# Cross-attention over 12,544 keys, fused with self-attention and experts: projection products dealt 7, 5 or 2 to a head slot, key additions in the slot of their product, bias rows for the drain loaded in step 23

**Trace summary.** How to read it: one execution, slowest core, us unless ns; L and a number is a source line. 1 busy time by engine, 2 the same in 40 slices (tenths; PEclk the granted TensorE clock), 3 DMA queues, 4 the chain that set the end, 5 groups by cost and what they waited for, 6 DMA issues and landing times.

```text
span 1306.8 us, 26039 instructions
## 1 busy us (share of the span) xinstructions
PE 1202.0 (92%) x8728; PEld 933.0 (71%) x8728; DVE 962.9 (74%) x1697; ACT 795.7 (61%) x1771; POOL 761.5 (58%) x1070
## 2 busy tenths in 40 slices
PE   5689999999999999999999999999998769989998
PEld 4567777777777777777777777777776544568886
DVE  3667777777787777877777777778776751479998
ACT  3456666666666666666666666666665631457875
POOL 5987877778777787777787777877772000000000
PEclk9899999999999999999999999999998889999999
DMA  8036665566755567655667555675544599639991
GB/s 273 18 83 153 177 170 156 155 167 162 201 144 157 151 159 201 162 155 157 173 163 186 154 148 161 162 202 148 161 119 107 138 391 344 273 132 360 362 363 47
DMA packets 133250, 238.27 MB, mean 182 GB/s; under 512 B 18176, under 2 KB 45312, under 8 KB 132736
## 3 DMA queue, kind: packets, MB, share of 16 engines
q1 hardware_dynamic: 133120, 236.62, 61.7%
HBM read 142.43 MB, written 17.04 MB: 122 GB/s over the span
## 4 chain that ended last, share of the span: by engine, by line
PE 61%; DVE 18%; issue 7%; ACT 6%; POOL 4%; SPq 2%; DMA 2%; POOLq 0%; DVEq 0%; ACTq 0%
PE ps L1250 20%; PE ps L1148 11%; DVE small L972 8%; PE ps L1308 8%; PE ps L1272 6%; PE ps L1340 3%; PE ps L1420 2%; PE ps L1423 2%; ACT p L739 2%; PE ps L1426 2%; ACT kb L658 2%; SPq L307 1%; DVE kb L951 1%; DVE small L974 1%; PE ps L1441 1%
## 5 line engine op out<-in xcount | busy, mean ns | idle before, releaser
L1250 PE MATMUL ps<-w_text,cx_blocks 128*128 128x512 f32 x2016 | 544.8, 400 | 39.6 <-DVE v_second L963 11.3
L1250 PEld LDWEIGHTS ps<-w_text,cx_blocks 128*128 128x128 f32 x2016 | 373.4, 190 | 135.8 <-issue 60.4
L739 ACT ACTIVATE p<-ps,small 128x512 f32<-128x512 f32 (+2 forms) x400 | 271.2, 678 | 318.1 <-DVE small L974 317.8
L972 DVE TENSOR_REDUCE small<-ps 128x1 f32<-128x512 f32 (+2 forms) x400 | 270.3, 676 | 194.4 <-PE ps L1272 190.0
L1148 PE MATMUL ps<-ident,p 128*128 128x128 f32 x1584 | 240.4, 274 | 3.1 <-DVE pt L994 2.8
L1148 PEld LDWEIGHTS ps<-ident,p 128*128 128x128 f32 x1584 | 198.1, 141 | 55.1 <-issue 5.4
L1272 PE MATMUL ps<-k_stack,q_stack 96*128 96x512 f32 (+1 forms) x400 | 192.9, 482 | 8.7 <-DMA k_stack<-kt_hi 4.4
L554 POOL TENSOR_TENSOR cx_blocks<-cx_sum,cx_blocks 128x256 fp32r<-128x256 f32 x192 | 151.5, 789 | 15.1
L994 DVE COPY pt<-ps 128x512 f32<-128x512 f32 (+1 forms) x200 | 135.0, 675 | 2.1 <-PE ps L1148 1.8
L974 DVE TENSOR_TENSOR small<-small 128x1 f32<-128x1 f32 x400 | 126.1, 315 | 13.7
L552 POOL TENSOR_TENSOR cx_blocks<-cx_sum,small 128x256 fp32r<-128x256 f32 x192 | 121.2, 631 | 19.7 <-PE ps L1250 12.2
(11 more groups left out here) (211 smaller groups left out, 1875.4 us busy)
## 6 DMA issues: line engine op xcount, KB each, us to landing
expert<-experts SPq DMA_DIRECT2D x34, 1536.0 KB, 8.7
k_stack<-kt_hi SPq DMA_DIRECT2D x384, 128.0 KB, 2.4
cx<-ctx_t SPq DMA_DIRECT2D x49, 512.0 KB, 4.2
k_stack<-kt_lo SPq DMA_DIRECT2D x192, 128.0 KB, 2.4
codes<-codes SPq DMA_DIRECT2D x64, 256.0 KB, 4.2
code_scale<-code_scales SPq DMA_DIRECT2D x256, 64.0 KB, 3.5
scaled<-codes SPq DMA_DIRECT2D x64, 256.0 KB, 4.3
weight_q<-scaled SPq DMA_DIRECT2D x1, 4096.0 KB, 14.0
```

The lines of the kernel that those rows point to most:

```text
L739: eng.activation(pb[:, lo:hi], ps_s[h % NS][:, lo:hi], exp, bias=nm[1 - par][:, h:h + 1], accum_out=ls[1 - par][:, h:h + 1]).then_inc(e_ex ...
L972: eng.tensor_reduce(ngm[:, h:h + 1], ps_s[h % NS][:, lo:hi], AX.X, ALU.max, negate=True).then_inc(e_gm, 1)
L1250: last = eng.matmul(ps_a[(p + i + 1) % 2][:, :], blk[:, i, a, c * P:(c + 1) * P], w_t[:, i, w, c * D:(c + 1) * D], start=(i in FRESH and c ...
```

**Starting point.**

- median of 3 runs: 1307.75 us (1307.54 to 1310.04)
- the profiled execution's own time: 1308.5 us
- its span in the profile: 1306.8 us
- granted TensorE clock, mean over the span: 0.984 of 2.4 GHz
- TensorE (PE) busy: 1202.0 us, 92%
- VectorE (DVE) busy: 962.9 us, 74%
- ScalarE (ACT) busy: 795.7 us, 61%
- GpSimd (POOL) busy: 761.5 us, 58%
- share of the chain of waits: PE, DVE, issue, ACT, POOL: 61%, 18%, 7%, 6%, 4%

**Computes.**

```python
def xattn(x, context):            # NH = 16 heads of HD = 32, DIM = 512
    ctx_img = context[:, :257]
    ctx_txt = context[:, 257:]
    q = rms_norm(x @ q_w + q_b, norm_q_w)              # 128 rows
    k = rms_norm(ctx_txt @ k_w + k_b, norm_k_w)
    v = ctx_txt @ v_w + v_b
    k_img = rms_norm(ctx_img @ k_img_w + k_img_b, norm_k_img_w)
    v_img = ctx_img @ v_img_w + v_img_b
    out = attention(q, k, v) + attention(q, k_img, v_img)
    return out @ o_w + o_b

x = x + xattn(layernorm(x), ctx_2048)
x = x + self_attention(layernorm(x))                   # 16 heads of 128
x = x + experts(layernorm(x))                          # top 4 of 32, two shared
```

**Change tried.**

- The 42 products of a pair are dealt 7, 7, 7, 2, 5, 7, 5, 2 over the slots 0 to 7 and 7, 5, 7, 2, 5, 7, 7, 2 over the slots 8 to 15, in place of 5 or 6 in each.
- The transposes of the four key tiles move from slots 4, 5, 7, 10 to slots 4, 6, 7, 9, and stand after the first two or three products of their slot.
- The bias additions of the key tiles stand in the slot in which their product ends (slots 0, 1 and 7 of each half instead of 1, 2 and 8), those of the values in slots 5 and 6 instead of 6 and 7. The squares, the scaling and the high and low splits of the keys move accordingly.
- The transposed probabilities are stored by VectorE for six heads (0, 1, 7, 8, 10, 15) and by ScalarE for ten, in place of eight each.
- The rows `o_b`, `v_b`, `v_img_b` for the end of the cross-attention are loaded at the end of step 23 instead of the beginning of step 24, and the four operations of VectorE that scale the image part and add rows go from slots 2, 4, 6, 8 to 8, 9, 13, 15 of step 24.

```diff
--- before.py
+++ after.py
@@ -267,7 +267,16 @@
 
             return (loop or 1 <= s < NG), (loop or s + 1 < NG), (loop or 1 <= s <= NG), (loop or s >= 2)
 
-        KT_SLOTS, KT_HIGH = (4, 5, 7, 10), (5, 6, 8, 10)
+        NPROD = NPOS * 3 * CD
+        PROD = ((0, 7, 14, 21, 23, 28, 35, 40, NPROD), (0, 7, 12, 19, 21, 26, 33, 40, NPROD))
+        KT_SLOTS, KT_AFTER = (4, 6, 7, 9), (2, 2, 2, 3)
+        KT_HIGH, KT_LOW = (5, 6, 7, 9), (5, 6, 8, 9)
+        BY_DVE = (0, 1, 7, 8, 10, 15)
+        BY_ACT = tuple(h for h in range(NH) if h not in BY_DVE)
+
+        def stored(by, g, h):
+
+            return g * len(by) + sum(x <= h for x in by)
 
         def mask(s, loop):
 
...
@@ -350,11 +359,6 @@
                     else:
                         eng.wait_ge(e_qk, (s - 1) * NH)
                     stack(1, not loop and s == 1, s * (2 * NPOS) if nxt else None)
-                if not loop and s == NG - 1:
-                    for b in range(2):
-                        eng.wait_ge(e_cs[b], 16 * (NW // 2))
-                    for i, n in enumerate(["o_b", "v_b", "v_img_b"]):
...
+                if not loop and s == NG - 2:
+                    for b in range(2):
+                        eng.wait_ge(e_cs[b], 16 * (NW // 2))
+                    for i, n in enumerate(["o_b", "v_b", "v_img_b"]):
+                        eng.dma_start(o_rows[:, i, :], rows_of(t[n])).then_inc(e_orows, 16)
 
             steps(eng, step)
 
...
@@ -581,8 +590,8 @@
                     key_norm(s, 3, 1)
                 if nxt:
                     split_first(1)
+                    split(1, 2, sum_y[:, :, :], 2)
                     key_norm(s + 1, 0, 1)
-                    split(1, 2, sum_y[:, :, :], 2)
                 scale_codes(s * W_STEP - (W_FIRST * W_STEP - 1), (m + 1) % 2, loop)
                 if not loop and s == 0:
                     eng.wait_ge(e_wlo, NPOS + 1)
...
@@ -704,49 +713,76 @@
                     image()
                 if not loop and s == 1:
                     eng.wait_ge(e_wlo, NPOS + 1)
-                for h in range(NH // 2 if (not loop and s == 0) else 0, NH):
-                    p, k = h // (NH // 2) - 1, h % (NH // 2)
+                def store(h):
+
                     gp, hp = (g, h - 3) if h >= 3 else (g - 1, h - 3 + NH)
-                    if hp % 2 == 1 and ((score and h >= 3) or (end and h < 3)):
+                    if hp in BY_ACT and ((score and h >= 3) or (end and h < 3)):
                         eng.wait_ge(e_pt, gp * NH + hp + 1)
                         if loop or s >= 2 or hp >= NPT:
                             eng.wait_ge(e_pv, gp * (NH // HC) + (hp - NPT) // HC + 1)
                         n = P * (IT if (not loop and gp == 0) else GT)
                         eng.activation(pt_sb[hp % NPT][:, 0:n], ps_pt[hp % 2][:, 0:n], copy).then_inc(e_pta, 1)
-                    if cur and h in KT_HIGH:
-                        if h == KT_HIGH[0]:
-                            for e in e_stk:
-                                eng.wait_ge(e, s * (16 * NST * HC))
-                        keys_high(s, KT_HIGH.index(h), 1)
...
-                        eng.wait_ge(e_nm, g * NH + h + 1)
-                        if loop or g > 0 or h >= NP:
-                            eng.wait_ge(e_pt, g * NH + h + 1 - NP)
-                        pb = p_sb[h % NP]
-                        if not loop and s == 2:
-                            eng.activation(pb[:, 0:1], zero_col, copy).then_inc(e_mask, 1)
-                        eng.activation(pb[:, lo:hi], ps_s[h % NS][:, lo:hi], exp,
-                                                  bias=nm[1 - par][:, h:h + 1], accum_out=ls[1 - par][:, h:h + 1]).then_inc(e_exp, 1)
-                    if cur and h in (2, 4, 9):
-                        scale_keys(s, (2, 4, 9).index(h) + 1, 1)
-                    if nxt and h == 13:
-                        scale_keys(s + 1, 0, 1)
-                    if end and h == 5:
+
+                def store_product(p, i):
+
+                    dst, done = ((u2_sb, e_u2), (p5_sb, e_p5))[i - 2]
+                    eng.wait_ge(e_pp, s * (2 * NPOS) + (NPOS * p + i + 1))
+                    if loop or s > 0:
+                        eng.wait_ge(e_v, s * GT + (2 * p + GT))
+                    eng.activation(dst[:, :], ps_a[(p + i + 1) % 2][:, :], copy).then_inc(done, 1)
+
+                def exponential(h):
+
+                    eng.wait_ge(e_nm, g * NH + h + 1)
+                    if loop or g > 0 or h >= NP:
+                        eng.wait_ge(e_pt, g * NH + h + 1 - NP)
+                    pb = p_sb[h % NP]
+                    if not loop and s == 2:
+                        eng.activation(pb[:, 0:1], zero_col, copy).then_inc(e_mask, 1)
+                    eng.activation(pb[:, lo:hi], ps_s[h % NS][:, lo:hi], exp,
+                                              bias=nm[1 - par][:, h:h + 1], accum_out=ls[1 - par][:, h:h + 1]).then_inc(e_exp, 1)
+
+                for h in range(NH // 2 if (not loop and s == 0) else 0, NH):
+                    if cur and h == KT_HIGH[0]:
+                        for e in e_stk:
+                            eng.wait_ge(e, s * (16 * NST * HC))
+                        keys_high(s, 0, 1)
+                    if end and h == 4:
                         eng.wait_ge(e_pv, (s - 2) * (NH // HC) + NH // HC)
                         if loop or s > 2:
                             eng.wait_ge(e_ot, (s - 2))
                         eng.activation(ot_sb[:, :], ps_o[:, :], copy).then_inc(e_oc, 1)
+                    if (cur and h == 3) or (nxt and h == 11):
+                        store_product(h // 8 - 1, 2)
+                    if nxt and h == 13:
+                        store_product(0, 3)
+                    if cur and h == 2:
+                        square_keys(s, 2, 1)
+                    if h not in (8, 9):
+                        store(h)
+                    if cur and h == 0:
+                        square_keys(s, 1, 1)
+                    if cur and h == KT_HIGH[1]:
+                        keys_high(s, 1, 1)
+                    if cur and h == KT_HIGH[3]:
+                        keys_high(s, 3, 1)
+                    if score:
+                        exponential(h)
+                    if cur and h in (1, 3):
+                        scale_keys(s, (h + 1) // 2, 1)
+                    if cur and h == 4:
+                        store_product(-1, 3)
+                    if cur and h == 7:
+                        square_keys(s, 3, 1)
+                        keys_high(s, 2, 1)
+                    if cur and h == 8:
+                        scale_keys(s, 3, 1)
+                    if h in (8, 9):
+                        store(h)
+                    if nxt and h == 10:
+                        square_keys(s + 1, 0, 1)
+                    if nxt and h == 14:
+                        scale_keys(s + 1, 0, 1)
                 if score:
...
@@ -904,13 +940,13 @@
 
             def image_part(h):
 
-                if h == 2:
+                if h == 8:
                     eng.wait_ge(e_orows, 48)
                     chain(eng.reciprocal(rl, l_st[0]))
-                if h == 4:
+                if h == 9:
                     chain(eng.tensor_tensor(by_head(o_st[0]), by_head(o_st[0]), rl.unsqueeze(2).broadcast_to((P, NH, HD)), ALU.mult))
-                if h in (6, 8):
-                    chain(eng.tensor_tensor(o_st[0][:, :], o_st[0][:, :], o_rows[:, h // 2 - 2, :], ALU.add))
+                if h in (13, 15):
+                    chain(eng.tensor_tensor(o_st[0][:, :], o_st[0][:, :], o_rows[:, (h - 11) // 2, :], ALU.add))
 
             def step(eng, s, m, loop=False):
                 cur, nxt, score, end = parts(s, loop)
...
@@ -947,7 +983,7 @@
 
                     j = 3 if p == -1 else 1
                     done(p, 6)
-                    eng.wait_ge(e_kt, s * GT + (2 if j == 3 else 0))
+                    eng.wait_ge(e_kt, s * GT + (2 if j == 3 else GT))
                     eng.tensor_tensor(kb[KB_OF[j]][:, :], bank(p, 6), k_bias[1][:, :], ALU.add).then_inc(e_kb, 1)
 
                 def values(p, k):
...
+                        eng.wait_ge(e_pt, gp * NH + hp + 1)
+                        if loop or s >= 2 or hp >= NPT:
+                            eng.wait_ge(e_pv, gp * (NH // HC) + (hp - NPT) // HC + 1)
+                        n = P * (IT if (not loop and gp == 0) else GT)
+                        eng.tensor_copy(pt_sb[hp % NPT][:, 0:n], ps_pt[hp % 2][:, 0:n]).then_inc(e_pte, 1)
+
                 for h in range(NH // 2 if (not loop and s == 0) else 0, NH):
-                    if not loop and s == NG - 1:
-                        image_part(h)
                     if score:
 
                         old = nm_init if (not loop and s in (1, 2)) else nm[par]
@@ -972,26 +1016,29 @@
                         eng.tensor_reduce(ngm[:, h:h + 1], ps_s[h % NS][:, lo:hi], AX.X, ALU.max, negate=True).then_inc(e_gm, 1)
                         eng.wait_ge(e_gm, g * NH + h + 1)
```

(84 more changed lines are left out.)

**Predicted.** TensorE was taken to set the pace between the image part and the drain. Savings of 34 (waits) + 7 (step 24) + 3 (last key stacking) = 44 us gave 1307.75 - 44 = 1264 us, range 1254 to 1286.

**Effect.** Run time went down by 4.4%.

The changed kernel took 1251.66 us (median of 4 runs, 1247.37 to 1254.46), the kernel before 1308.89 us beside it (median of 4): a ratio of 0.956, 95% interval 0.952 to 0.959, or 57 us less. That is less than the four runs differ among themselves; the distance from the forecast itself, 12 us, is not.

The account below looks back on a forecast made before the run.

Parts of the forecast that it names:

- TensorE sets the pace, and four waits a step are what can be won: Between image part and drain: TensorE works without a gap except at four places in a step of about 39.7 us.
- These waits come to 39.7 us, of which I expect 34: From 100 to 960 us: TensorE's four waits total 15.6 + 10.5 + 8.0 + 5.6 us; nearly all go, 34 us.
- With two products beside a batch and seven elsewhere the slots come out alike, and each awaited operation comes before its use: Steady steps: nearly equal slots give VectorE and ScalarE time where short; awaited operations finish earlier, so nearly all four waits go.
- Bias rows: 7 us: Step 24: loading rows a step earlier removes TensorE's 5.50 us gap and about 2 us of slow work behind it.
- Earlier fourth key tile, 3 us in the drain: After the steady steps: the earlier fourth key tile starts the last stacking of keys earlier, counted as 3 us.
- The fear of ScalarE: Steady steps: ScalarE's moved work delays exponentials, TensorE waits 2.5 us a step instead of 1.9; 1315 us; chance of slower 0.06.

**Why the prediction was right in direction and too small.**

**The main cause.** The gain is time that TensorE no longer waits in the steady steps. A step took 40.12 us before and takes 37.78 us now, measured from one start of the transposes of the attention output (they come once a step, in slot 12) to the next; with VectorE's maximum cut to 64 keys, so that TensorE has no wait in these steps, the changed kernel's step is 37.31 us. That is the packed step, and the losses over it fell from 2.81 to 0.47 us a step. Over the 21 steps from step 2 to step 23 that is 49.2 of the 61.2 us between the two profiles (57 us between the medians); 3.1 us came before step 2, which no run explains, 7.9 us in step 24, 1.0 us behind it. The prediction's sum was 34 us for the steady steps, 7 for step 24 and 3 for the drain.

**"TensorE sets the pace, and four waits a step are what can be won": right.** The matmuls are the same, and both orders have the same packed step: 37.31 us in the uneven one, 37.32 us in the even one (38.00 us measured with the short maximum, less 0.68 us of waits that were left, worked out from their starts). The uneven order is not faster in itself.

**"These waits come to 39.7 us, of which I expect 34": the step that failed.** The idle time that the profile shows in front of an instruction was taken as the whole price of its wait. The idle time was 1.89 us a step, the true loss 2.81 us, or 59 us over the 21 steps instead of 39.7. Even with 0.47 us a step left over, 49 us were won. Each of the four waits cost about 0.2 us more than the idle time in front of it. Most of that, about 0.16 us, is the modelled end of the matmul before, which reaches that far into the gap; where the wait is for a bank, another 0.07 us lies in the products behind it, which take 1.47 us for six instead of 1.40. Waits of up to about 0.2 us show no idle time at all in the profile's rows: with the stores of the probabilities dealt evenly again, the changed kernel shows almost none and takes as long, 37.8 us a step. This term accounts for the 15 us between 34 and 49, and so for the miss of the range.

**"With two products beside a batch and seven elsewhere the slots come out alike, and each awaited operation comes before its use": right for the four waits, and it takes both halves.** The uneven deal alone, on the old places of the additions, made nine waits a step: 46.9 us a step and 1467.35 us, 12% slower than before. The new places with the even deal took 39.8 us a step, 0.3 less than before; that kernel's 1299.91 us hold the early bias rows too, which alone gave 1302.75. Together deal and places take 37.8 us a step and 1251.66 us. That the deal alone would hurt so much was not foreseen: the estimate made before that run ended at 1325 us. All four waits went, but a new one came, in slot 7, for the low part of a key tile; it costs 0.41 of the 0.47 us that are left.

**"Bias rows: 7 us": right.** Loading them a step earlier, alone, gave 8.7 us in step 24 and a total of 1302.75 us against 1311.39 us; in the whole change step 24 became 7.9 us shorter. 5.5 us of the 8.7 was the gap; the rest fits the matmuls behind it, which ran at a granted clock of 0.50 (three products in 1.62 us instead of 0.86), while with the rows loaded earlier the clock stays at 1.00 there. In the whole change step 24 has a slow stretch of its own: TensorE waits 1.7 us for the scaled fourth key tile, and from 960 to 965 us the clock is at 0.50.

**"Earlier fourth key tile, 3 us in the drain": wrong in size.** From slot 12 of step 24 to that of the last step the drain became 0.7 us shorter. The wait for the stacked keys (1.0 us before) went, and the waits for exponentials fell from 3.5 to 1.0 us, but the transposes of the probabilities now wait 7.3 us by the rows for the stores ahead of them, where they waited 3.1 us before. Why they do was not tested.

**The fear of ScalarE** (ten stores instead of eight, four operations in slot 7) came to nothing: with eight stores the changed kernel takes 1251.62 us, with ten 1251.66 us, and in the steady steps of the latter TensorE shows no wait for ScalarE.

**What to carry to other kernels.**

Where an engine is nearly full, price a wait by the distance between starts, against the same pair of instructions where nothing waits, and not by the idle time in front of it; a few steady steps between two landmarks give the sum at once. When a software pipeline is dealt anew, the shares of the producer and the places of the consumer are one decision: measured apart, the one cost 6.8 us a step and the other gave 0.3, together they gave 2.3. A kernel with one operation of the consumer made shorter shows the packed length of a step and so what is left to win, here 0.47 us of 37.78.

**What the runs showed of the hardware.**

- A matmul's recorded end reaches over the next start: two 128x512 products last 0.64 us by the record while the next instruction starts 0.48 us after them. A wait of about 0.2 us (0.48 stretched to 0.69 us) leaves no idle time in the rows, one of 0.41 us leaves 0.26 us.
- Behind a wait for a bank the products themselves were a little late: six took 1.47 us from the first start to the next instruction's, 1.40 us where nothing waited.
- The clock fell with the 5.5 us gap in step 24: three products took 1.62 us behind it and 0.86 ahead of it. In the steady part, with waits of up to 1.0 us, it stayed at 1.00, and so it did with waits of up to 1.5 us where the uneven deal stood alone. Stretches of the kernel before (busy us of each engine, then the granted clock, DMA share, GB/s), in the gap, behind it and somewhat later:

```profile
1000.00:1001.00 1.00, 0.00 (x0) 0.00 (x0) 0.97 (x3) 0.16 (x1) 0.00 (x0) 0.50 0.00 0
1002.00:1005.00 3.00, 3.00 (x27) 2.21 (x30) 1.38 (x4) 2.43 (x7) 1.09 (x2) 0.50 0.02 5
1008.00:1012.00 4.00, 3.66 (x22) 2.88 (x21) 3.15 (x6) 3.84 (x9) 0.00 (x0) 1.00 0.00 0
```

  A share of 0.50 is 1.2 GHz, 1.00 is 2.4 GHz. In the kernel after it fell too, behind the wait of 1.7 us for the fourth key tile in step 24; the same view in that wait and behind it:

```profile
957.00:958.00 1.00, 0.00 (x0) 0.00 (x0) 0.97 (x3) 1.00 (x4) 0.00 (x0) 1.00 0.00 0
960.00:965.00 5.00, 4.21 (x41) 3.14 (x41) 3.56 (x8) 2.52 (x6) 0.00 (x0) 0.50 0.66 152
```
